# First retention of a two-layer retention and expert kernel: the third and fourth scatter pairs of a sequence held for other matmuls

### What does this kernel compute?

```python
x = L0_attn_x                                        # (16, 512, 128) float32
x = _layernorm(x + _L0_attn_ref(x, ...))             # first retention: 4 heads, rotary, decay mask
x = _layernorm(x + _L0_ffn_ref(x, ...))              # 8 experts, the best 2 of each token
x = _layernorm(x + _L1_attn_ref(x, ...))             # second retention: 8 heads
x = _layernorm(x + _L1_ffn_ref(x, ...))              # 8 experts, the best 2 of each token
return x

# inside the first retention
scores = einsum('bhtd,bhsd->bhts', q, k) * decay_mask[None]
o = einsum('bhts,bhsd->bhtd', scores, v)
o_n = o * rsqrt(mean(o * o, axis=-1) + EPS) * g_norm_w
return (o_n * silu(g)).reshape(B, T, H * dv) @ Wo.T

# inside the experts
weights_BSK, indices_BSK = top_k(softmax(x @ router_kernel), 2)
```

### What does the change do?

Pair 2 of a sequence moves from the step in which it is e, where it followed the router's logits of d, to the head of the next step, where it waits for the scores of b, as pair 3 did. Pair 3 stays in that step, behind pair 2, and waits for the projections of k of sequence a (`k_mm`) in place of the scores. The power for d (`norm.power`) still follows in program order. Both pairs move only for sequences 0 to 10; the last five are scattered in one go as before. The number of instructions of every engine that do arithmetic or move data is unchanged, but for a one-element operation that stands ahead of a pair that waits.

```diff
                     def body(ts):
-                        z, _, b, c, d, e, f = ts
+                        z, a, b, c, d, e, f = ts
                         if f and not (isinstance(f.n, int) and f.n >= SEQS - 5):
                             if b:
-                                router.scatter_pair(pool, f, 3, sc_mm, b.n + 1)
+                                router.scatter_pair(pool, f, 2, sc_mm, b.n + 1)
+                            else:
+                                router.scatter_pair(pool, f, 2)
+                            if a:
+                                router.scatter_pair(pool, f, 3, k_mm, a.n + 1)
                             else:
                                 router.scatter_pair(pool, f, 3)
                         if d and b:
...
                             router.scatter_pair(pool, e, 0)
                             if z:
                                 router.scatter_pair(pool, e, 1, router.tp, d.n + 1)
-                                router.scatter_pair(pool, e, 2, router.lg_mm, d.n + 1)
                             else:
                                 for q in range(1, 4):
                                     router.scatter_pair(pool, e, q)
```

### Where does the old version spend its time?

How to read it: one execution, slowest core, us unless ns; L and a number is a source line. 1 busy time by engine, 2 the same in 40 slices (tenths; PEclk the granted TensorE clock), 3 DMA queues, 4 the chain that set the end, 5 groups by cost and what they waited for, 6 DMA issues and landing times. The chain is left out here.

```text
span 1352.9 us, 33745 instructions
## 1 busy us (share of the span) xinstructions
PE 1135.1 (84%) x10118; PEld 1031.2 (76%) x10119; DVE 917.8 (68%) x2572; ACT 725.7 (54%) x1859; POOL 732.5 (54%) x913
## 2 busy tenths in 40 slices
PE   7999999993289999468999999951999999999930
PEld 6899999983189999446767767740999999999930
DVE  4798888883467777247888887735666666666626
ACT  2344444432167777244656665531666666666637
POOL 0257777775447777611366665675244444444447
PEclk9999999995589999779999998965999999999975
DMA  8111112000333333142221220112111111111138
GB/s 250 50 56 59 39 45 76 28 29 30 89 98 104 106 104 102 49 148 77 92 73 58 61 94 24 32 40 74 53 55 55 55 52 54 54 55 54 40 127 266
DMA packets 81530, 101.72 MB, mean 75 GB/s; under 512 B 15154, under 2 KB 59698, under 8 KB 81010
## 3 DMA queue, kind: packets, MB, share of 16 engines
q1 hardware_dynamic: 55730, 60.96, 15.7%
q0 software_dynamic: 17280, 35.69, 8.0%
q10 hardware_dynamic: 8448, 4.20, 1.1%
HBM read 60.93 MB, written 44.11 MB: 78 GB/s over the span
## 5 line engine op out<-in xcount | busy, mean ns | idle before, releaser
L1081 POOL DMA_INDIRECT expert_out<-e_ysb,e_idx x284 | 293.3, 1033 | 280.3 <-ACT e_ysb L1120 182.2
L1229 PE MATMUL banks<-e_x_hi,e_w_hi 128*128 128x256 f32 x852 | 254.7, 299 | 0.2 <-DVE e_h L1200 0.2
L1229 PE MATMUL banks<-e_x_hi,e_w_lo 128*128 128x256 f32 x852 | 242.7, 285 | 0.0
L1229 PE MATMUL banks<-e_x_lo,e_w_hi 128*128 128x256 f32 x852 | 242.5, 285 | 0.0
L1239 PE MATMUL banks<-w_dn,e_h 128*128 x1704 | 213.2, 275 | 0.0
L1200 DVE TENSOR_TENSOR e_h<-banks,e_sgl 128x512 f32<-128x512 f32 x213 | 147.1, 691 | 95.3 <-PE banks L1229 93.3
L1239 PEld LDWEIGHTS banks<-w_dn,e_h 128*128 128x128 f32 x1704 | 203.0, 192 | 0.0
L1107 ACT ACTIVATE e_sgl<-banks 128x512 f32<-128x512 f32 x213 | 127.3, 598 | 114.2 <-PE banks L1229 104.1
L1229 PEld LDWEIGHTS banks<-e_x_hi,e_w_hi 128*128 128x128 f32 x852 | 164.7, 193 | 0.4 <-issue 0.4
L1229 PEld LDWEIGHTS banks<-e_x_lo,e_w_hi 128*128 128x128 f32 x852 | 164.8, 193 | 0.0
L1229 PEld LDWEIGHTS banks<-e_x_hi,e_w_lo 128*128 128x128 f32 x852 | 164.5, 193 | 0.0
(11 more groups left out here) (278 smaller groups left out, 2537.6 us busy)
## 6 DMA issues: line engine op xcount, KB each, us to landing
e_xg<-scattered SPq DMA_DIRECT2D x142, 130.0 KB, 2.0
b_cy<-expert_out SPq DMA_DIRECT2D x32, 256.0 KB, 3.0
f_y<-expert_out SPq DMA_DIRECT2D x32, 256.0 KB, 4.0
expert_out<-e_ysb,e_idx POOLq DMA_INDIRECT x284, 2.2
a_xb<-in_x SPq DMA_DIRECT2D x16, 256.0 KB, 2.9
out<-f_x ACTq DMA_DIRECT2D x16, 256.0 KB, 4.4
scattered<-in_spare SPq DMA_DIRECT2D x2, 1040.0 KB, 6.3
scattered<-in_spare SPq DMA_DIRECT2D x16, 130.0 KB, 2.9
```

What stands on the lines that cost most here:

```text
L1081: nc.gpsimd.indirect_dma_start(out=expert_out, out_offset=bass.IndirectOffsetOnAxis(ap=idx[d.slot][:, i:i + 1], axis=0), in_=ysb[d.slot][: ...
L1229: mm = nc.tensor.matmul(banks[bank_of(j, c)][:, i * ROWS:(i + 1) * ROWS], w_[c.slot][:, g, f:f + P], x_[c.slot][:], start=(k == 0), stop=( ...
```

### How long did it take before?

| | |
|---|---|
| time, median of 3 runs | 1352.49 us (1350.46 to 1356.03) |
| time of the profiled execution | 1354.7 us |
| span of the profiled execution | 1352.9 us |
| busy over the span: PE, PEld, DVE, ACT, POOL | 1135.1, 1031.2, 917.8, 725.7, 732.5 us |
| scatters of the first retention on POOL (L452) | 128, 129.2 us busy, mean 1010 ns |
| inverse root on POOL (L661) | 16, 53.4 us busy, mean 3341 ns |

### What did the forecast say?

TensorE was taken to bound the kernel where the change acts, busy 18.05 of 18.10 us a step. A loss of 2.4 us in 11 steps, 26 us, on 1352.5 gave 1378.5; the prediction was 1378 us, range 1369 to 1388.

### Faster or slower?

The kernel now needs 2.4% more time.

| | before | after |
|---|---|---|
| median | 1352.27 us (1347.64 to 1357.95, 10 runs) | 1383.85 us (1381.61 to 1394.25, 10 runs) |
| profiled execution, and its span | 1354.7, 1352.9 us | 1383.27, 1381.4 us |
| last normalization of the first retention starts (L248) | 335.4 us | 370.4 us |

The kernel became slower by a ratio of 1.0242, with a 95% interval of 1.0214 to 1.0269. The medians lie 31.6 us apart; the ratio is taken over all the runs, the two medians alone would give 1.0234.

The account below looks back on a forecast made before the run.

Parts of the forecast that it names:

- Moving the third pair costs nothing: GpSimd, head of the step: pair 2 takes pair 3's former place, covered by the idle time before the power; no cost.
- The held fourth pair delays the power by 2.1 us: GpSimd: pair 3 waits for the projections of k, ends near 206.8 us, so the power starts about 2.1 us later.
- The landing of the pair ties with the power and adds a few tenths: Before ScalarE's normalization: pair 3's second scatter lands near 208.2 us, tying with the delayed power; may add a few tenths.
- 2.4 us a step, 26 us in all: Steps with sequences 0 to 10 as f: 2.1 to 2.8 us each, likely 2.4, in 11 steps, 26 us.
- Nothing is given back later: After the 11 slower steps: no later part of the kernel wins back any of the 26 us.

### Why was the prediction right, and where its sum fell short?

The main cause: the fourth pair of scatters, held until the projections of k are done, occupies GpSimd at the very moment when VectorE's variance arrives. It pushes GpSimd's power, ScalarE's normalization and TensorE's transposes 2.0 to 2.2 us later in most of the 11 steps that hold a pair. TensorE, busy 18.05 of 18.10 us in a step of the kernel before, cannot make that up: the trace of the changed kernel shows 30.6 us of idle TensorE at these transposes, and the kernel went from 1352.3 to 1383.9 us. The forecast was 1378 us within 1369 to 1388.

- *Moving the third pair costs nothing.* Right. With that move alone, the kernel took 1349.0 us, 0.9994 of the time before. GpSimd had 2.19 us of idle time ahead of the power, and the pair went into it, with 1.46 us left.
- *The held fourth pair delays the power by 2.1 us.* Right, though the forecast's own times, 206.8 and 204.78 us, give 2.0. In one step of the changed kernel the power starts 2.1 us after its variance is ready. The wait in itself is not the reason: with the wait and no scatter behind it the kernel took 1349.8 us, 0.9997 of the time before. With one of the two scatters held it took 1366.7 us, so the cost grows with the work behind the wait.
- *The landing of the pair ties with the power and adds a few tenths.* The tie is right, the addition is too small. ScalarE may not overwrite the rows until the scatters that read them have landed. In 7 of the 11 steps its wait was ended by a landing, in 4 by the power. With the landing taken out of the normalization's way the kernel still took 1378.5 us, 1.0223 of the time before; with the power ahead of the pair and the landing left in, 1414.4 us, since the pair then goes out later. So the delayed power is enough by itself to stall TensorE, and so is the landing once the pair goes out behind the power.
- *2.4 us a step, 26 us in all.* This term was too small: the medians lie 31.6 us apart, and the traces show 35.0 us at the end of the first retention. The part of the power alone was sized well: with the landing out of the way, the stage was 25.5 us longer in the trace than in the kernel before. Two things were left out of the term.
  - *Landings that come late.* The wait for the projections of k ends 0.8 to 1.0 us before SyncE's next loads start. TensorE's waits were 1.96 to 2.52 us in the three steps without a load, 2.03 to 2.17 in the five with one load of 256 KB, 3.00 and 3.25 in the two with four loads, and 7.28 in the one with a transfer of 1040 KB, shown below. The longest three hold 7.2 us more than three waits of the usual 2.1. With the landing out of the way no wait in the steps with a held pair was longer than 2.52 us. That the loads hold up the landing is read from this order; no run moved a load.
  - *TensorE's clock.* In three steps its busy time rose from about 18.1 to 19.6 to 19.7 us at a granted clock of 0.87 to 0.92: 4.8 us together. The last of the eleven, with fewer matmuls, ran at 0.92 too.
  - Over the whole stage TensorE was busy 5.3 us longer than in the kernel before, and idle 29.8 us longer: the 30.6 us of these waits, less 1.1 us that the kernel before already had there, with 0.3 us elsewhere. That is the growth of 35.0 us in the trace.
- *Nothing is given back later.* The trace shows no later part that gains by the change. The 3 us between 35.0 in one pair of traces and 31.6 between the medians stay open; the fastest executions of the two kernels, 1347.6 and 1381.6 us, lie 34.0 us apart.

The longest step of the changed kernel, SyncE's queue in the timeline (start us, time to issue), and in the view of DMA issues from 239 to 252 us, us to landing:

```profile
242.36 0.37 SPq L614 DMA_DIRECT2D a_xb<-in_x  x1
242.95 0.64 SPq L474 DMA_DIRECT2D scattered<-in_spare  x1
...
scattered<-in_spare SPq DMA_DIRECT2D x1, 1040.0 KB, 8.1
```

The same step, GpSimd and ScalarE in the timeline:

```profile
243.04 0.97 POOL L452 DMA_INDIRECT scattered<-a_r_x,a_r_idx  x1 [0.31 <-issue]
...
250.89 1.65 ACT L248 ACTIVATE a_r_x<-a_r,a_n_bias,a_n_rstd 128x128 f32<-128x128 f32 x4 [8.07 <-DMA scattered<-a_r_x,a_r_idx]
```

The transfer of 1040 KB is issued 0.1 us before the second scatter of the fourth pair. ScalarE, which needs that scatter landed, starts 250.89 - 243.04 = 7.9 us after its issue, where a scatter of this kind lands in 2.4 us in the median of the kernel before. In the kernel before the pair went out earlier in the step, and no normalization waited for a landing.

The scatter's own record does not show any of this: it ends after 0.97 us. The Trainium skill, page "Perfetto Trace Analysis", section "DMA Instruction — SWDGE (GPSIMD)", says that such a record ends when the descriptors are written and not when the data have moved; the traces agree, with 0.97 us for the instruction and 2.4 us to the landing in the median of the kernel before.

What was not tried: the 1040 KB transfer at another time, and the fourth pair behind both the power and GpSimd's inverse root. With the power ahead of the fourth pair, its landing out of the normalization's way, and the inverse root still behind it, the kernel took 1369.7 us. TensorE's wait at the normalized rows was gone, but in the trace the stage was still 22.8 us longer than in the kernel before: TensorE idled 7.3 us longer, with about 0.6 us a step for the late inverse root, and was busy 15.5 us longer, some 10 of them in four steps at a lowered clock.

### What carries over to other kernels?

A wait put into an engine's list holds everything behind it, so price the instructions that come after the held one, not the wait: here the wait was free and 2.6 us of scatters behind it cost 31.6 us in 11 steps. Look for slack by its place in the step: GpSimd was idle a quarter of the time, but at the moment to which the pair was held the next thing in its list was already due on TensorE's path. And ask who waits for the landing of a transfer that you delay, and which loads start at that moment.

### What was not expected of the hardware?

TensorE's granted clock fell to its lower level, 1.2 of 2.4 GHz, after short waits. In the run with both the power and the landing out of the way, a wait of 0.81 us in a stretch of full clock was followed by 2-us stretches at 0.61, 0.50 and 0.50 although TensorE was busy all through them; a like wait of 0.78 us in another step was followed by nothing. Of the five waits of about 0.8 us in ten steps of that run, four were followed by a lower clock; of the five of about 0.5 us, none. In the changed kernel two waits of one length differed in the same way:

```profile
205.53 0.66 PE L330 MATMUL banks<-c_ident,a_r_x 128*128 128x128 f32 x4 [2.15 <-ACT a_r_x L248]
225.75 1.11 PE L330 MATMUL banks<-c_ident,a_r_x 128*128 128x128 f32 x4 [2.15 <-ACT a_r_x L248]
```

Both waits are 2.15 us long. Behind the first the clock stayed at 1.00 and the transposes took 0.66 us, behind the second they took 1.11 us. The window view of the kernel after, at that second wait:

```profile
224.00:226.00 2.00, 0.25 (x1) 0.25 (x2) 1.30 (x3) 1.95 (x5) 2.00 (x1) 0.86 0.00 0
226.00:228.00 2.00, 2.00 (x9) 1.81 (x9) 0.88 (x2) 2.00 (x5) 1.83 (x3) 0.50 0.00 0
```

The Trainium skill, page "TensorE: Matmul & The Clock Gate", section "Part 1: The HAM clock gate", gives these two levels and says that the clock follows how busy TensorE has been; this trace agrees on the levels, 1.00 and 0.50 of full speed, with values between them only where a stretch holds both. So a stall of TensorE has a price beyond its length that some steps pay and others don't: 1.5 to 1.7 us of longer busy time in three of the eleven steps of the changed kernel, and some 10 us in four steps of the other run, where the waits in all ten steps made only 6.4 us.
